# Graph attention on one core: a second group of blocks times V by seven products

### What is the reference?

```python
def attention(x, adj, W_q, b_q, W_k, b_k, W_v, b_v):      # x: 3327 x 512, adj: 3327 x 3327 of 0 and 1, W: 512 x 512
    q, k, v = x @ W_q.T + b_q, x @ W_k.T + b_k, x @ W_v.T + b_v
    z = (q @ k.T) / sqrt(512) * adj
    z = where(z == 0, -10000, z)
    return relu(softmax(z, axis=1) @ v)
out = layernorm(x + attention(...), eps=1e-5)             # all float32
```

### Which lines change?

Blocks 0 and 3 of both tiles form one group and blocks 2 and 5 another, in place of one group of blocks 1 and 4. Both groups' products add up in the same half banks; the four buffers of exponentials are shared in turn. The second group's T2, T4 and T3 lie where A was (and behind it), so T2 and T4 are written after the last product with A. The two sums that ScalarE and VectorE read first are copied together; the adding of shares, their scaling and the reading of the output banks stand in one step of VectorE. One buffer holds the residual rows, and the last tile's come into a buffer of the adjacency. For the last pair the two tiles are finished one after the other.

```diff
...
-    GROUP = 1
-    AT_11, AT_22, AT_21, AT_12 = range(4 * GROUP, 4 * GROUP + 4)
-    FACTORS_AT = [[i] for i in range(STEPS)]
-    FACTORS_AT[AT_11], FACTORS_AT[AT_22], FACTORS_AT[AT_21], FACTORS_AT[AT_12] = ["A11"], ["A22"], [], ["A12", "S1"]
-    for later, name in enumerate(("S3", "S2", "S4")):
-        FACTORS_AT[AT_12 + 1 + later].append(name)
+    GROUPS = (0, 2)
+    AT = [{"A11": 4 * n, "A22": 4 * n + 1, "A21": 4 * n + 2, "A12": 4 * n + 3} for n in GROUPS]
+    GROUP_BLOCK = {at[kind]: (kind, place) for place, at in enumerate(AT) for kind in at}
+    FACTORS_AT = [[] if GROUP_BLOCK.get(i, (None,))[0] == "A21" else [GROUP_BLOCK.get(i, i)] for i in range(STEPS)]
+    for place, at in enumerate(AT):
+        for later, kind in enumerate(("S1", "S3", "S2", "S4")):
+            FACTORS_AT[min(at["A12"] + later, STEPS - 1)].append((kind, place))
+    S1_STEP, S2_STEP, S4_STEP = ([at["A12"] + later for at in AT] for later in (-1, 0, 1))
...
-    LAG_U = STEPS + PRODUCT_STEP[FACTORS.index("S2")] + 1
+    LAG_U = STEPS + PRODUCT_STEP[FACTORS.index(("S1", len(GROUPS) - 1))] + 1
...
-    LAST_ORDER = [k for k in range(NF) if FACTORS[k] not in (10, 13)] + [FACTORS.index(10), FACTORS.index(13)]
+    LAST_ORDER = [k for k in range(NF) if FACTORS[k] not in (12, 13)] + [FACTORS.index(12), FACTORS.index(13)]
...
-        A = sbuf("A", [P, KD, 2, D], f16)
+        A_and_T = sbuf("A_and_T", [P, 3 * 4 * 2 * HD], f16)
+        A = A_and_T[:, 0:KD * 2 * D].rearrange("p (k h n) -> p k h n", k=KD, h=2)
...
-        x_in = [sbuf(f"x_in{i}", [P, D], f32) for i in range(2)]
+        x_in = sbuf("x_in", [P, D], f32)
...
-        sum_1, sum_6 = (g_bank[0][:, i * HD:(i + 1) * HD] for i in range(2))
-        sum_7, sum_5 = (g_bank[1][:, i * HD:(i + 1) * HD] for i in range(2))
...
+        sum_1, sum_5 = (g_bank[0][:, i * HD:(i + 1) * HD] for i in range(2))
+        sum_7, sum_6 = (g_bank[1][:, i * HD:(i + 1) * HD] for i in range(2))
...
-        T2, T3, T4 = (T_all[:, i * 8 * HD:(i + 1) * 8 * HD].rearrange("p (c h n) -> p c h n", c=4, h=2) for i in range(3))
+        T2, T4, T3 = ([region[:, i * 8 * HD:(i + 1) * 8 * HD].rearrange("p (c h n) -> p c h n", c=4, h=2)
+                       for region in (T_all, A_and_T)] for i in range(3))
...
+        def instance(p, place):
+            return p * len(GROUPS) + place
+        def e_slot(p, kind, place):
+            k, block = instance(p, place), SLOT_OF_SUM.get(kind, kind)
+            return e[3] if block == "A12" else e[(k + ("A11", "A22", "A21").index(block)) % 3]
+        def combined_by(p, kind, place):
+            return 4 * instance(p, place) + SUM_ORDER.index(kind) + 1
...
+            def load_residual(t):
...
-                    sp.wait_ge(resid_added, t - 1)
-                    sp.wait_ge(stats_ready, t - 1)
-                load_x(t, odd)
+                    sp.wait_ge(resid_added, t)
+                load_x(t, 0)
...
                 else:
-                    sp.wait_ge(t_built, 16)
+                    sp.wait_ge(t_built, 16 * len(GROUPS))
...
-                if s >= LAG_N and j in (4, 5):
-                    odd = j - 4
-                    store(2 * p + odd, odd)
-                    if 2 * p + odd + 2 < TILES:
-                        load_residual(2 * p + odd + 2, odd)
+                if s >= LAG_N and j in (4, 8):
+                    t = 2 * p + (j == 8)
+                    store(t, t % 2)
+                    if t + 1 < TILES - 1:
+                        load_residual(t + 1)
+                if s == COUNT + 2:
+                    load_last_residual()
...
-                nc.gpsimd.tensor_tensor(parts[:, :, 1, :], whole, parts[:, :, 0, :], ALU.subtract).then_inc(t_built, 1)
+            for i in range(len(GROUPS)):
+                pool.wait_ge(v_low, node_chunks[i][1].stop)
+                wait(pool, t_built, 16 * i)
+                for whole, b in ((f_1, B11[i]), (f_3, B12[i]), (f_2, B22[i]), (f_4, B21[i])):
+                    nc.gpsimd.tensor_tensor(whole, b[:, :, 0, :], b[:, :, 1, :], ALU.add).then_inc(t_built, 1)
...
+                    nc.gpsimd.tensor_tensor(parts[:, :, 1, :], whole, parts[:, :, 0, :], ALU.subtract).then_inc(t_built, 1)
+                if i == 1:
+                    pool.wait_ge(g_product, KD * len(QUADS))
+                for k, (whole, parts) in enumerate(((f_2, T2[i]), (f_4, T4[i]))):
+                    nc.gpsimd.tensor_copy(parts[:, :, 0, :], whole).then_inc(t_built, 1)
+                for k, (whole, parts) in enumerate(((f_2, T2[i]), (f_4, T4[i]))):
+                    pool.wait_ge(t_built, 16 * i + 13 + k)
+                    nc.gpsimd.tensor_tensor(parts[:, :, 1, :], whole, parts[:, :, 0, :], ALU.subtract).then_inc(t_built, 1)
...
-                if s % STEPS in TARGET:
-                    act.wait_ge(t_built, 16)
-                    if p > 0:
-                        act.wait_ge(p_low, factor_index(p - 1, "S4") + 1)
+                if s % STEPS in GROUP_BLOCK:
+                    act.wait_ge(t_built, 16 * len(GROUPS))
+                    kind, place = GROUP_BLOCK[s % STEPS]
+                    before = instance(p, place) - 1
+                    if before >= 0:
+                        q, other = divmod(before, len(GROUPS))
+                        gone = {"A11": "S1", "A22": "S3", "A21": "S2", "A12": "S4"}[kind]
+                        act.wait_ge(p_low, factor_index(q, (gone, other)) + 1)
+                        if kind == "A11":
+                            act.wait_ge(combined, combined_by(q, "S2", other))
+                        if kind == "A21":
+                            act.wait_ge(combined, combined_by(q, "S4", other))
...
-            def copy_sum_1(p):
-                act.wait_ge(multiplied, multiplied_by(factor_index(p, "S2")))
+            def copy_sums(p):
+                act.wait_ge(multiplied, multiplied_by(factor_index(p, ("S1", len(GROUPS) - 1))))
                 wait(act, stored[0], 16 * p)
-                copy(y[0][:, left], sum_1).then_inc(sum_1_copied, 1)
+                copy(y[0][:, left], sum_1).then_inc(sums_copied, 1)
+                wait(act, stored[1], 16 * p)
+                copy(y[1][:, right], sum_5).then_inc(sums_copied, 1)
...
+            def combine(p, kind, place):
+                A11, A12, A21, A22 = (e_slot(p, block, place) for block in ("A11", "A12", "A21", "A22"))
+                S1, S2, S3, S4 = (e_slot(p, name, place) for name in ("S1", "S2", "S3", "S4"))
+                done = 4 * instance(p, place)
+                if kind == "S1":
+                    dve.wait_ge(probs_ready, p * STEPS + AT[place]["A21"] + 1)
+                    dve.wait_ge(p_low, factor_index(p, ("A22", place)) + 1)
+                    nc.vector.tensor_tensor(S1, A21, A22, ALU.add).then_inc(combined, 1)
+                if kind == "S3":
+                    dve.wait_ge(combined, done + 1)
+                    nc.vector.tensor_tensor(S3, A11, A21, ALU.subtract).then_inc(combined, 1)
+                if kind == "S2":
+                    dve.wait_ge(combined, done + 2)
+                    dve.wait_ge(p_low, factor_index(p, ("A11", place)) + 1)
+                    nc.vector.tensor_tensor(S2, S1, A11, ALU.subtract).then_inc(combined, 1)
+                if kind == "S4":
+                    dve.wait_ge(combined, done + 3)
+                    dve.wait_ge(p_low, factor_index(p, ("A12", place)) + 1)
+                    nc.vector.tensor_tensor(S4, A12, S2, ALU.subtract).then_inc(combined, 1)
...
             def add_shares(p):
-                dve.wait_ge(sum_1_copied, p + 1)
-                wait(dve, stored[1], 16 * p)
+                dve.wait_ge(sums_copied, 2 * (p + 1))
+                dve.wait_ge(multiplied, multiplied_by(factor_index(p, ("S2", len(GROUPS) - 1))))
                 nc.vector.tensor_tensor(y[0][:, right], sum_6, y[0][:, left], ALU.add).then_inc(shares_added, 1)
                 dve.wait_ge(shares_added, 4 * p + 1)
                 nc.vector.tensor_tensor(y[1][:, left], sum_7, y[0][:, right], ALU.add).then_inc(shares_added, 1)
                 dve.wait_ge(shares_added, 4 * p + 2)
-                nc.vector.tensor_tensor(y[1][:, right], sum_5, y[1][:, left], ALU.add).then_inc(shares_added, 1)
-                nc.vector.tensor_tensor(y[0][:, right], sum_5, y[0][:, right], ALU.add).then_inc(shares_added, 1)
+                nc.vector.tensor_tensor(y[0][:, right], y[0][:, right], y[1][:, right], ALU.add).then_inc(shares_added, 1)
+                dve.wait_ge(shares_added, 4 * p + 3)
+                nc.vector.tensor_tensor(y[1][:, right], y[1][:, right], y[1][:, left], ALU.add).then_inc(shares_added, 1)
...
             def take_out(p, odd):
                 t = 2 * p + odd
-                dve.wait_ge(multiplied, multiplied_by(factor_index(p, (12, 13)[odd])))
...
+                for last in ((12, ("S4", len(GROUPS) - 1)), (13,))[odd]:
+                    dve.wait_ge(multiplied, multiplied_by(factor_index(p, last)))
+                dve.wait_ge(shares_scaled[odd], p + 1)
```

(200 more changed lines are left out.)

3 lines of the change are left out of this document (2 added, 1 removed).

### Where does the old version spend its time?

One profiled execution on the slowest core, in us unless ns is written; L12 is line 12 of the kernel. 1 busy time (PEld: TensorE's weight loads), 2 busy tenths in 40 slices (PEclk: granted clock), 3 DMA queues, 4 the chain that ended last, 5 costly groups with the idle time before them and its releaser, 6 DMA issues.

```text
span 1030.0 us, 15066 instructions
## 1 busy us (share of the span) xinstructions
PE 1014.5 (98%) x5420; PEld 531.4 (52%) x5420; DVE 749.2 (73%) x1344; ACT 439.1 (43%) x934; POOL 52.9 (5%) x49
## 2 busy tenths in 40 slices
PE   8999999999999999999999999999999999999996
PEld 4444445446455464554644645546455464554653
DVE  6884626887686866968778677687686866968774
ACT  4653554454344334443354433435344344443361
POOL 0005700000000000000000000000000000000000
PEclk9999999999999999999999999999999999999999
DMA  8971124565466475664655646557475575654664
GB/s 282 200 166 38 75 89 123 132 150 128 123 164 133 107 171 132 149 143 108 169 134 133 158 103 166 141 112 168 121 164 133 108 169 133 152 121 105 139 138 93
DMA packets 289782, 140.96 MB, mean 137 GB/s; under 512 B 249143, under 2 KB 252470, under 8 KB 289709
## 3 DMA queue, kind: packets, MB, share of 16 engines
q1 hardware_dynamic: 287072, 135.26, 55.4%
q10 hardware_dynamic: 2636, 4.75, 1.5%
HBM read 67.08 MB, written 12.58 MB: 77 GB/s over the span
## 4 chain that ended last, share of the span: by engine, by line
PE 94%; DMA 3%; DVE 1%; SPq 1%; issue 0%; ACT 0%; POOL 0%; POOLq 0%; ACTq 0%; DVEq 0%
PE bank L910 18%; PE bank L912 18%; PE bank L911 18%; PE bank L1025 13%; PE bank L1027 13%; PE bank L1026 13%; DMA pT<-stage 1%; DMA xT<-stage 1%; DMA T<-in_x_dram 1%; DVE stage L780 0%; SPq L356 0%; ACT stage L493 0%; SPq L353 0%; DVE row_stats L847 0%; DVE y L844 0%
## 5 line engine op out<-in xcount | busy, mean ns | idle before, releaser
L910 PE MATMUL bank<-xT,G 128*128 128x512 f16 (+1 forms) x728 | 265.1, 364 | 0.7 <-ACT probs L584 0.7
L912 PE MATMUL bank<-xT,G 128*128 128x512 f16 (+1 forms) x728 | 265.1, 364 | 0.0
L911 PE MATMUL bank<-xT,G 128*128 128x512 f16 (+1 forms) x728 | 265.1, 364 | 0.0
L758 DVE SCALAR_TENSOR_TENSOR probs<-bank,r_all,adj_ring 128x512 f32<-128x512 f32 (+1 forms) x182 | 129.5, 711 | 151.7 <-PE bank L912 150.7
L1025 PE MATMUL bank<-V,pT 128*128 128x512 f16 (+1 forms) x676 | 234.3, 347 | 0.3 <-DMA pT<-stage 0.3
L1027 PE MATMUL bank<-V,pT 128*128 128x512 f16 (+1 forms) x676 | 234.3, 347 | 0.0
L1026 PE MATMUL bank<-V,pT 128*128 128x512 f16 (+1 forms) x676 | 234.3, 347 | 0.0
L493 ACT ACTIVATE adj_ring<-adj_ring 128x512 f32<-128x512 f32 (+1 forms) x182 | 107.2, 590 | 184.7 <-DMA adj_ring<-in_adj_dram 184.6
L493 ACT ACTIVATE stage<-probs 128x512 f16<-128x512 f32 (+1 forms) x136 | 80.1, 589 | 133.5 <-DMA pT<-stage 131.1
L762 DVE SCALAR_TENSOR_TENSOR probs<-probs 128x512 f32<-128x512 f32 (+1 forms) x182 | 119.0, 654 | 6.3
L768 DVE TENSOR_REDUCE mins<-probs 128x1 f32<-128x512 f32 (+1 forms) x182 | 117.9, 648 | 6.2
(11 more groups left out here) (119 smaller groups left out, 989.8 us busy)
## 6 DMA issues: line engine op xcount, KB each, us to landing
adj_ring<-in_adj_dram SPq DMA_DIRECT2D x150, 256.0 KB, 2.8
x_in<-in_x_dram SPq DMA_DIRECT2D x27, 256.0 KB, 2.8
out_dram<-y SPq DMA_DIRECT2D x25, 256.0 KB, 2.4
G<-g_kept SPq DMA_DIRECT2D x11, 512.0 KB, 3.8
g_kept<-probs SPq DMA_DIRECT2D x5, 1024.0 KB, 4.3
pT<-stage SPq DMA_TRANSPOSE x221, 2.8
adj_ring<-in_adj_dram SPq DMA_DIRECT2D x25, 127.5 KB, 2.8
T<-in_x_dram ACTq DMA_DIRECT2D x8, 256.0 KB, 3.0
```

The source lines that it names most:

```text
L758: nc.vector.scalar_tensor_tensor(out=u, in0=score_bank[SCORE_BANK[s % STEPS]][:, 0:width[b]], scalar=r_all[:, t:t + 1], in1=adj_t[s % RING ...
L910: nc.tensor.matmul(dst, lhs[0], rhs[0], start=(j == 0), stop=False)
L911: nc.tensor.matmul(dst, lhs[0], rhs[1], start=False, stop=False)
L912: return nc.tensor.matmul(dst, lhs[1], rhs[0], start=False, stop=(j == n - 1))
```

### What were the times without the change?

| | |
|---|---|
| time, median of 3 runs | 1031.02 us (1030.33 to 1032.44) |
| profiled execution: time / span | 1032.18 us / 1030.0 us |
| TensorE busy | 1014.5 us (98% of the span) |
| VectorE busy | 749.2 us (73%) |
| ScalarE busy | 439.1 us (43%) |
| GpSimd busy | 52.9 us (5%) |
| chain that ended last, by engine | TensorE 94%, DMA 3%, VectorE 1% |
| DMA queue 1, share of 16 engines | 55.4% |

### Did it help?

Faster: a run takes 0.54% less time than it did.

The changed kernel took 1025.40 us (median of 4 runs, 1024.35 to 1027.82) against 1031.32 us before (4 runs, 1030.33 to 1032.44); the ratio is 0.9946, 95% interval 0.9934 to 0.9958. The profiled execution took 1027.82 us, its span is 1025.6 us.

What follows compares the result with a forecast made beforehand. TensorE was taken to set the time, busy for all 65.00 us between 460 and 525 us. From 1031 us, 18 less for products, 1 more for waits and 2 more at the end gave 1016 us, range 1011 to 1026.

Steps and rivals of the forecast that it cites:

- The saving in TensorE's work: In each pair, 48 wide products give way to 84 narrow ones: 1.4 us less per pair, 18 us for 13 pairs.
- VectorE is not the limit in the steady pairs: In the middle pairs, VectorE's load rises from about 49.6 to 54.4 us in 64.2, still not limiting on average.
- The rival: In each pair, VectorE's burst holds score or output banks; TensorE waits 1.6 us, 21 in all, near 1036; slower 0.10.
- Three score banks give two steps of slack ... I give 1 us in all: At VectorE's joint step of shares, scaling and bank readings (4.7 us), about 8 us slack hides most; 1 us cost.
- About 2 us more: At the kernel's end, last pair's shares and scaling follow its last products, tiles finish one by one: about 2 us more.
- GpSimd's second build costs nothing: During the first pair's score blocks, 34 us without a product with V, GpSimd's second build can end at no cost.

### Why was the prediction right in direction and wrong in size?

The main cause: the shorter products do save about 15 us of TensorE's time, as forecast, but more than half of it goes at the end of the kernel, where the last two pairs' products run without scores between them. There TensorE, by the starts of its matmuls, waited 8.5 us in the profiled execution, against 0.5 us before, and lost 2.4 us more at half clock; in a second profile of the same kernel it was 8.2 us and none. The forecast was 15 us less, and the time fell by 5.9 us. It lies just inside the range of 1011 to 1026, but not by the forecast's reasoning, which had 1 us for such waits.

- **The saving in TensorE's work** was put at 1.4 us for a pair, 18 us in all. The period of a pair went from 66.18 to 65.00 us, so it is 1.185 us and 15.4 us. The term was mis-sized because the cost of a narrow matmul was worked out from the 357 matmuls that the trace shows in a 65 us window (65.6 us for a pair of 360), and that window is no fair share of a pair: two of the 357 began before it, and the part of the pair that it leaves out holds five wide matmuls and no narrow one. From a matmul to the same one a pair later the trace has all 360, in 66.18 us. The starts give 0.109 us for a narrow matmul, not 0.106, and 48 x 0.2158 - 84 x 0.1092 is 1.185 us, all that was measured. The Trainium skill says, in "TensorE: Matmul & The Clock Gate", section "Wait — 56ns, not 53.3ns?", that matmuls at full clock start N columns / 2.4 GHz plus about 2.5 ns apart; for 256 columns that is an estimate of 109.2 ns, and the trace agrees with 0.109 us. So a product cut in two pays the fixed part twice: in the trace 2 x 0.1092 us against 0.2158.
- **VectorE is not the limit in the steady pairs**: this held. It is busy for 54.24 of 65 us, and TensorE for all 65.00; the share work in one step costs nothing there. From the first score matmul to the last no matmul begins more than 0.03 us late. The rival, a wait of 1.6 us in each pair, did not come.
- **"Three score banks give two steps of slack ... I give 1 us in all"** is the step that failed: the waits behind VectorE's run of share work were put at 1 us, as scores would hide them. The slack is made of scores, and there are none after 963 us; TensorE's waits there grew by 8.0 us. In the last two pairs TensorE has only products of 1.3 to 2.6 us to cover VectorE. There the share work (with the reading of the output banks) holds VectorE for 5.0 us ahead of the low halves. And the one residual buffer, for which the forecast had no term, holds VectorE for 2.95 us: its refill is issued only at 991.41 us, 0.2 us before VectorE is free for it. With the share work of the last pair but one cut to one column (part of the output is then left out), the wait of 1.3 us for the output bank went; the next one stayed at 1.9 us, as in one of the two profiles of the changed kernel. With a buffer for each of the last three residuals, VectorE's wait went and 4.5 us of TensorE's late waits became 1.1. Each alone moved the median by only about 1 us (1024.44 and 1024.46 us against 1025.40), which their intervals do not tell from the changed kernel; both together gave 1020.52 us, 5 us less, clear of it. So the two together are shown for about 5 us of the loss, and how they share it is not; 3.2 us of waits stay.
- **A further possible cause is seen in the traces and was not tested.** The two longest waits of the changed kernel, 2.5 and 2.6 us, each end as a transpose lands 4.6 and 4.5 us after its issue, against a median of 2.8, and while each was under way a 16 KB packet of an instruction queue was moved. The first of the waits that stay with both edits ends with such a transpose too (4.65 us). If they had landed in 2.8 us, the two waits would be some 3.5 us shorter, an estimate from these times. So the edits may also have worked by moving transposes away from such packets.
- **"About 2 us more" at the end** counted only the finishing of the last two tiles. From the start of the last matmul to the end of the span it was 9.0 us before and 9.6 after (10.3 in the second profile): that part is right in kind and smaller than forecast. The end that mattered begins 50 us earlier: from the last score matmul to the last product it was 45.8 us before and 52.6 after, with less work in it.
- **The clock** was no term of the forecast. It is granted at 1.00 before the pauses. In one profile of the changed kernel it was 0.50 behind a pause of 2.6 us, in the other it stayed at 1.00 behind one as long; with the residuals' own buffers it was 0.80 over 5 us, behind a pause of 2.4 us. The Trainium skill's page "TensorE: Matmul & The Clock Gate", section "HAM oscillation — how this bites in real kernels", tells of waits for DMA that put the array back to half clock; the trace agrees with the fall to 0.50 after 1006 us, behind a wait of 2.5 us (2.6 by starts) for a transpose, and the second profile shows such a wait without it.
- **GpSimd's second build costs nothing**: this held. The first score matmul starts at 160.4 us in both kernels, GpSimd's last sum ends at 166.2 us, and no matmul from the first score to the last begins late.

The sum, by spans: 1030.0 - 15.4 of work + 8.0 of waits + 2.4 of slow matmuls + 0.6 behind the last matmul = 1025.6 us, the span measured.

### What carries over to other kernels?

A wait that a steady loop hides is hidden by other work; before giving it slack, look at the stretch where that work has ended, here the last two pairs without scores, and lay the loop's serial pieces (one long run of VectorE, one buffer that is refilled) beside what TensorE has left there. Price a matmul from the distance of neighbouring starts, not from a count in a window that isn't a whole period. Where several small waits stand in a row, take them away together before judging them: alone each of two gave about 1 us here, together 5.

### What did the runs show of the hardware?

The same VectorE operation (512 columns, float32 in, float16 out, 11 of them between 130 and 160 us, while TensorE makes the products with A) took much longer while GpSimd built the second group's sums. VectorE's groups by shape in that stretch, before and after:

```profile
L742 DVE TENSOR_TENSOR probs<-probs 128x512 f16<-128x512 f32 x11 | 7.6, 692 | 20.9 <-ACT probs L493 20.9
```

```profile
L791 DVE TENSOR_TENSOR probs<-probs 128x512 f16<-128x512 f32 x11 | 19.4, 1767 | 7.9 <-ACT probs L530 7.7
```

692 ns became 1767 on average; with GpSimd busy for 22.27 of the 30 us, where it did nothing before. That cost no time here, since VectorE had been waiting for 20.9 us in that stretch and still waits for 7.9.

Transposes landed later while a packet of an instruction queue was under way. In the changed kernel's trace, 259 transposes for the products with V are issued after 200 us. The 76 with such a packet in their time took a median of 3.6 us from issue to landing, the other 183 a median of 2.8 and at most 3.8; all 29 that took over 4 us are among the 76. In the other four traces with two groups a few of those over 4 us come without one (1 of 31 to 4 of 37). No run changed this alone.
